# Cross attention and routed experts on one core: final pad places, another order of the first blocks, scatter in two parts, five unread products

**Trace summary.** One profiled execution on the slowest core, in us unless ns is written; L12 is line 12 of the kernel. 1 busy time (PEld: TensorE's weight loads), 2 busy tenths in 40 slices (PEclk: granted clock), 3 DMA queues, 4 the chain that ended last, 5 costly groups with the idle time before them and its releaser, 6 DMA issues.

```text
span 446.4 us, 9206 instructions
## 1 busy us (share of the span) xinstructions
PE 376.4 (84%) x2713; PEld 293.1 (66%) x2714; DVE 256.5 (57%) x694; ACT 214.1 (48%) x342; POOL 166.1 (37%) x174
## 2 busy tenths in 40 slices
PE   5547895988898888879968899679899999999990
PEld 3424654665565655645634489669899999999980
DVE  4547566689879897986586665273323333233230
ACT  2520563567555656643343577513444444454440
POOL 5020162634707466350151304353433433433432
PEclk9856898999989999995675899969999999999997
DMA  6599279394955949284050622964343333334340
GB/s 196 122 221 150 52 226 213 112 171 160 202 184 139 217 144 208 73 217 144 1 208 9 200 85 61 270 155 75 48 73 55 50 59 54 49 64 57 58 59 4
DMA packets 67516, 54.05 MB, mean 121 GB/s; under 512 B 11898, under 2 KB 64394, under 8 KB 67466
## 3 DMA queue, kind: packets, MB, share of 16 engines
q1 hardware_dynamic: 60076, 44.82, 40.8%
q0 software_dynamic: 7008, 8.43, 11.4%
q10 hardware_dynamic: 400, 0.40, 0.3%
HBM read 32.89 MB, written 21.18 MB: 121 GB/s over the span
## 4 chain that ended last, share of the span: by engine, by line
PE 53%; DVE 19%; DMA 12%; issue 6%; SPq 4%; POOL 2%; ACT 2%; POOLq 0%; DVEq 0%
PE bank L1006 18%; PE bank L1017 8%; DVE NEG L1145 7%; PE bank L857 5%; PE bank L961 5%; PE bank L932 4%; DMA out<-CTt,GG 3%; PE bank L893 3%; DMA wf<-qparts_d 3%; PE bank L836 2%; PE bank L945 2%; DMA GG<-slots 2%; DVE R L1182 2%; PE bank L866 2%; PE bank L904 2%
## 5 line engine op out<-in xcount | busy, mean ns | idle before, releaser
L1006 PEld LDWEIGHTS bank<-CX,KS 128*128 128x128 f32 x912 | 108.2, 193 | 4.4 <-issue 1.7
L1145 DVE TENSOR_REDUCE NEG<-bank 128x2 f32<-128x512 f32 x128 | 86.1, 685 | 41.6 <-PE bank L932 39.9
L1006 PE MATMUL bank<-CX,KS 128*128 128x128 f32 x912 | 109.1, 276 | 0.7 <-issue 0.6
L743 ACT ACTIVATE PR<-bank 128x512 f32<-128x512 f32 x128 | 73.2, 592 | 58.1 <-PE bank L945 57.5
L647 POOL DMA_INDIRECT out<-CTt,GG x38 | 58.9, 1551 | 100.5 <-DMA out<-CTt,GG 60.3
L783 ACT ACTIVATE KS<-wf 128x1536 f32 x40 | 59.2, 1484 | 43.5 <-PE bank L1006 42.5
L1017 PE MATMUL bank<-wp,QF 128*128 x228 | 57.5, 389 | 8.0 <-DVE CTt L1394 8.0
L932 PE MATMUL bank<-KS,wf 99*128 99x256 bf16 x224 | 45.8, 291 | 21.7 <-DVE NEG L1145 11.4
L1380 DVE COPY CX<-bank 128x256 f32<-128x256 f32 x39 | 16.6, 424 | 74.5 <-PE bank L986 74.5
L584 POOL DMA_INDIRECT slots<-R,slot x32 | 32.4, 1013 | 50.8 <-DVE slot L1251 41.3
L1017 PEld LDWEIGHTS bank<-wp,QF 128*128 128x128 f32 x228 | 41.1, 194 | 13.0 <-issue 8.8
(11 more groups left out here) (170 smaller groups left out, 470.1 us busy)
## 6 DMA issues: line engine op xcount, KB each, us to landing
wf<-in_L_ffn_c_fc SPq DMA_DIRECT2D x8, 768.0 KB, 5.5
XG<-slots SPq DMA_DIRECT2D x40, 128.0 KB
slots<-pad_row SPq DMA_DIRECT2D x8, 387.0 KB, 3.5
kparts_d<-KP SPq DMA_DIRECT2D x8, 384.0 KB, 2.5
KS<-kparts_d SPq DMA_DIRECT2D x8, 384.0 KB
KS<-kparts_d SPq DMA_DIRECT2D x24, 128.0 KB
qparts_d<-QP SPq DMA_DIRECT2D x8, 384.0 KB, 3.8
wp<-in_L_ffn_c_proj SPq DMA_DIRECT2D x8, 384.0 KB, 5.1
```

What stands on the lines that cost most here:

```text
L743: act.activation(PR[:, s % NPROB, :], STB[s % 2][:], ACT.Exp).then_inc(exp_done, 1)
L1006: ins = pe.matmul(bank[2 + 2 * u + g][:, c * P:(c + 1) * P], UP[u][:, (k * 2 + g) * FF + c * P:(k * 2 + g) * FF + (c + 1) * P], XTG[:, u, ...
L1145: dve.tensor_reduce(NEG[:, n % 2, t, 2 * hp:2 * hp + 2], MXB[m % 2][:].rearrange("p (i s) -> p i s", i=2), AX.X, ALU.max, negate=True).the ...
```

**Timings so far.**

| what | value |
|---|---|
| median of three runs | 446.92 us (445.7 to 449.64) |
| profiled execution: time, span | 448.35 us, 446.4 us |
| PE, DVE, ACT, POOL busy | 84%, 57%, 48%, 37% |
| SyncE issues, pad rows | x8, 387.0 KB each |
| attention's last logits and values end, blocks begin | near 258 us |
| hidden products of blocks 5 and 6 begin | 283.16, 295.64 us |
| hidden products of blocks 9 and 10 begin | 309.63, 315.30 us |
| longest wait of the weighing for its gates | 8.71 us, until 291.50 us |

**Task.**

```python
# x, ctx: (8, 256, 256) f32; 16 heads of 16; 8 experts, two per row
x = x + xattn(layernorm(x), ctx, ctx, mask, Wq, bq, Wk, bk, Wv, bv, Wo, bo)
# ffn on layernorm(x), 2048 rows:
scores = softmax(xf @ w_gate); weights, idx = top_k(scores, 2)
# each row goes to its two experts, at most 1024 rows to one
h = einsum('ecd,edf->ecf', exp_x, c_fc)      # 256 -> 768
a, g = split(h, 2); h = silu(a) * g
exp_out = einsum('ecf,efd->ecd', h, c_proj)  # 384 -> 256
x = x + sum over the two experts of gathered * weight
```

**Patch.** Pad rows are written from the final counts instead of those before the last batch, 128 per expert instead of 384, and are issued between the loads of blocks 8 to 11 instead of around block 6; the count product ahead of the last batch goes. The gates of block 3 are loaded before block 6. GpSimd adds blocks 0 and 1, not block 0 alone, before it scatters the second-last batch. In attention each scatter is cut in two, and its parts wait for value products. The vector engine's units for residual, statistics, normalization and split are moved, as is `NM0`. Five products of `wk` with the last context, written to a bank that nobody reads, are put into iterations 5 and 6. In the first blocks weighing goes ahead of routing, and the routing of the last two batches is spread over later steps.

```diff
-REGION = CAP + 3 * P
+REGION = CAP + P
...
-    "NM0": 10, "NM1": 2, "PF": 3, "V": 4, "WO": 6, "X2": 12, "LG": 13, "BO": 12,
+    "NM0": 11, "NM1": 2, "PF": 3, "V": 4, "WO": 6, "X2": 12, "LG": 13, "BO": 12,
...
-    "split 0": 7, "split 1": 0, "product 0": 13, "product 1": 2, "turn": 3, "slots": 5,
-    "residual": 8, "stats2": 9, "stats1": 10, "normalize2": 11, "choice": 14, "counted": 15,
+    "split 0": 9, "split 1": 0, "product 0": 13, "product 1": 2, "turn": 3, "slots": 5,
+    "residual": 7, "stats2": 8, "stats1": 11, "normalize2": 10, "choice": 14, "counted": 15,
...
+UNREAD = {(B - 3, 9): 0, (B - 3, 11): 1, (B - 2, 0): 2, (B - 2, 9): 3, (B - 2, 11): 4}
...
-                row = sp.value_load(pad_at[0:1, e:e + 1], min_val=0, max_val=XROWS - 3 * P)
-                sp.dma_start(slots[bass.ds(row, 3 * P), :].rearrange("(n p) f -> p n f", p=P),
-                             pad_row[:].unsqueeze(1).broadcast_to([P, 3, RW])).then_inc(slots_padded, 16)
+                row = sp.value_load(pad_at[0:1, e:e + 1], min_val=0, max_val=XROWS - P)
+                sp.dma_start(slots[bass.ds(row, P), :], pad_row[:]).then_inc(slots_padded, 16)
...
             load_block(5, 1)
-            sp.wait_ge(pad_at_ready, 1)
-            for e in range(0, 3):
-                pad_expert(e)
+            load_gates(3, 1)
             load_block(6, 0)
-            for e in range(3, 6):
-                pad_expert(e)
-            load_gates(3, 1)
-            for e in range(6, E):
-                pad_expert(e)
             for t in range(7, AHEAD):
                 load_block(t, t % 2)
                 load_gates(t - 3, (t - 3) % 2)
+                if t == AHEAD - 4:
+                    sp.wait_ge(pad_at_ready, 1)
+                for e in range(2 * (t - AHEAD + 4), 2 * (t - AHEAD + 5)) if t >= AHEAD - 4 else ():
+                    pad_expert(e)
...
+            def rows_of_values(count):
+
+                pool.wait_ge(av_done, count)
...
                 if 0 <= it - 2:
-                    scatter(it - 2)
+                    scatter_begin(it - 2)
+                    rows_of_values(UNITS // QUAD * it + 1)
+                    scatter_rows(it - 2, 0)
                 if 0 <= it - 1:
                     layernorm2(it - 1)
+                if 0 <= it - 2:
+                    rows_of_values(UNITS // QUAD * it + 2)
+                    scatter_rows(it - 2, 1)
                 if 0 <= it:
                     add_output_bias(it)
             add_output_bias(B - 1)
-            scatter(B - 3)
+            scatter_begin(B - 3)
+            rows_of_values(UNITS // QUAD * (B - 1))
+            scatter_rows(B - 3, 0)
+            rows_of_values(UNITS // QUAD * (B - 1) + 1)
+            scatter_rows(B - 3, 1)
...
-            add_block(0, 0)
+            for t in range(2):
+                add_block(t, t % 2)
             scatter(B - 2)
-            for t in range(1, 4):
+            for t in range(2, 4):
                 add_block(t, t % 2)
-            pool.wait_ge(slots_padded, 16 * (E + 1))
             scatter(B - 1)
...
+                elif kind == "UNREAD":
+                    pe.wait_ge(ct_ready, B)
+                    dst = take_bank(kind, n)
+                    for c in range(KC):
+                        for k in range(KC):
+                            ins = pe.matmul(dst[:, c * S:(c + 1) * S], wk[:, k, c * P:(c + 1) * P], CTt[:, 1, k, :],
+                                            start=k == 0, stop=k == KC - 1)
+                    ins.then_inc(misc_ready, 1)
...
             normalize2(B - 1)
+            weigh(0, 0)
             route_choice(B - 2)
             route_counted(B - 2)
-            weigh(0, 0)
-            route_gates(B - 2)
             rows_copy(3, 1)
             gated(2, 0)
+            weigh(1, 1)
+            route_gates(B - 2)
             route_slots(B - 2)
-            pad_places()
-            weigh(1, 1)
-            step(3, 1)
+            rows_copy(4, 0)
+            gated(3, 1)
             route_choice(B - 1)
             route_counted(B - 1)
-            step(4, 0)
+            weigh(2, 0)
+            rows_copy(5, 1)
+            gated(4, 0)
+            weigh(3, 1)
             route_gates(B - 1)
             route_slots(B - 1)
             rest_counts()
```

More of the change, by code:

```diff
@@ L87 @@
 LAST_MISC = {0: [("PF", B - 3)], 1: [("NM1", B - 1)], 3: [("CNT", KNOWN)], 6: [("WO", B - 2)]}
-TAIL_MISC = [("X2", B - 2), ("WO", B - 1), ("LG", B - 2), ("PF", B - 2), ("CNT", B - 1), ("X2", B - 1),
+TAIL_MISC = [("X2", B - 2), ("WO", B - 1), ("LG", B - 2), ("PF", B - 2), ("X2", B - 1),
              ("LG", B - 1), ("PF", B - 1), ("CNT", B)]
@@ L124, in misc_at @@
         pieces.append(("BO", 0))
+    if (it, unit) in UNREAD:
+        pieces.append(("UNREAD", UNREAD[it, unit]))
     return pieces + [(kind, it + rel) for kind, rel in MISC_PLAN if unit == AT[kind] and 0 <= it + rel]
@@ L569, in layernorm2, with scatter_begin @@
                 pool.tensor_tensor(rs2[:, q, :], rs2[:, q, :], mhalf[:], ALU.pow).then_inc(rs2_ready, 1)
-            def scatter(n):
+            def scatter_begin(n):
                 q = n % 2
@@ L581, in scatter, with scatter_rows @@
                 pool.wait_ge(slot_ready, n + 1)
+            def scatter_rows(n, t):
+                for k in range(TOPK):
+                    pool.indirect_dma_start(
+                        slots, bass.IndirectOffsetOnAxis(ap=slot[:, n % 2, t, k:k + 1], axis=0),
+                        R[:, n % 2, t, k, :], None, bounds_check=E * REGION - 1, oob_is_err=False).then_inc(scattered[n % 2], 16)
+            def scatter(n):
+                scatter_begin(n)
                 for t in range(TB):
[L583 to L586, removed]
+                    scatter_rows(n, t)
+            def rows_of_values(count):
+                pool.wait_ge(av_done, count)
             def ones_rows():
@@ L825, in take_bank @@
                 k = MISC_NO[kind, n]
-                if k >= 2:
+                if k >= 2 and MISC_ORDER[k - 2][0] != "UNREAD":
                     before_kind, m = MISC_ORDER[k - 2]
-                    count = {"LG": TB * (m + 1), "CNT": 1 if m == KNOWN else 2}.get(before_kind, m + 1)
+                    count = {"LG": TB * (m + 1), "CNT": 1}.get(before_kind, m + 1)
                     pe.wait_ge(EVACUATED[before_kind], count)
@@ L1047, in _ @@
             misc("PF", B - 2)
-            misc("CNT", B - 1)
             down(1, 1)
@@ L1296, in ahead_table @@
                 blocks_table(taken_incl[:], taken[:, 0:E], 0, AHEAD, None, ahead_ready)
[L1298 to L1305, removed]
             def rest_counts():
@@ L1311, in rest_counts @@
                 link(dve.tensor_scalar(cnt[:], misc_bank("CNT", B)[:, 0:E], float(CAP), None, ALU.min))
+                dve.scalar_tensor_tensor(out=pad_at[:], in0=expert_no[:], scalar=float(REGION), in1=cnt[:],
+                                         op0=ALU.mult, op1=ALU.add).then_inc(pad_at_ready, 1)
                 link(dve.tensor_tensor(cmp8[:], cnt[:].unsqueeze(2).broadcast_to([P, E, E]), blk_lim[:], ALU.is_gt))
@@ L1350, in _ @@
                         stats2_of(it - 1)
+                    if u == AT["normalize2"] and 0 <= it - 1:
+                        normalize2(it - 1)
                     if u == AT["stats1"] and 3 <= it + 4 < B:
@@ L1354, in _ @@
                         bias_columns()
-                    if u == AT["normalize2"] and 0 <= it - 1:
-                        normalize2(it - 1)
                     if u == AT["BO"] and it == 0:
```

**After the run.** Run time went down by 3.1%.

The changed kernel takes 432.9 us (median of ten runs, 428.21 to 436.46) beside 447.82 us for the kernel before on the same chips: a ratio of 0.9685, 95% interval 0.9635 to 0.9736. The forecast was 431 us, from 423 to 440. The profiled execution took 434.67 us with a span of 432.7 us.

The account below looks back on a forecast made before the run. It took two stretches as setting the end: first expert blocks, held by block 3's weighing waiting for gates, and attention, where the clock falls without projections. Sum: 446.9 - 8 - 5 - 4 + 1 = 431 us, between 423 and 440.

Parts of the forecast that it names:

- The first blocks: First expert blocks: loading block 3's gates before any pads moves its weighing from 291.50 to about 283 us; 8 us kept.
- after that the blocks run at the matrix engine's own pace: Expert blocks after block 3's earlier weighing: the matrix engine alone sets their pace, so 8 us count as kept.
- The unread products: Attention without projections left: five unread products, about 1.99 us each, stand where the clock fell; 5 us back, net.
- mostly in idle time of the matrix engine: Attention: the five unread products, each costing about a key product's 1.99 us, fall mostly where the matrix engine is idle.
- if the clock stays at its upper level: Attention after the projections, where the granted clock fell from 1.00 to 0.67: condition for the 5 us net gain.
- The normalization away from the bias addition: Attention: the 2.61 us normalization beside GpSimd's bias addition, and a like stretch of the scatter, are moved apart; 4 us gained.
- 4 us over the iterations: Attention iterations: total gain claimed from moving apart the normalization and bias addition, and a like stretch of the scatter.
- The late half of the last early scatter: Before the first expert block: half of this scatter waits for a value product, starting that block about 1 us later.

**Why the prediction came out right, and which terms were wrong.**

The main cause of the gain, by the medians and the traces, is the scatter of routed rows cut in two, which lets GpSimd do the small steps of the second layernorm between the parts. With only that edit on top of the new order of the first blocks the kernel took 435.92 us; with the first blocks alone, 444.55; with the vector engine's new units in its stead, 444.01; the kernel before took 449 to 450 us on the two chips of these runs. The ratios to the kernel before give the two parts 5.0 us instead of the 8.6 of the medians.

- **The first blocks, forecast at 8 us.** The gates of block 3 stood behind pad transfers; with them ahead, its weighing stopped waiting (it stands 24.7 us after the start of block 0, where it stood 32.8 us after), and blocks 0 to 6 ran 8.1 us quicker, as forecast. But the step "after that the blocks run at the matrix engine's own pace" failed. From block 6 to block 12 it was 31.7 us instead of 28.3, and 4.7 us were kept (60.6 us for 65.3). With the first blocks alone changed, the median fell by about 5 us (449.92 to 444.55), but the ratio to the kernel before, 0.9812, gives 8.5, so that it is the traces that show the loss: 60.4 to 62.5 us from block 0 to block 12 in every kernel with the new order. The gap ahead of block 7 stands where VectorE makes the table of the remaining blocks, from 280.30 to 284.49 us, before the copy that block 7 needs. Ahead of block 12 the weighing of block 9 stood idle for 5.00 us, for gates that were loaded behind the wait for all pads. With that load moved ahead of the wait the sum stayed at 60.4 us: in the chain of that run the rows of block 12, loaded behind the same wait at 304.45 us, held the block. What the wait for the pads costs, which are now written later, no run shows.
- **The unread products, forecast at 5 us.** The clock did rise, from 0.67 to 0.93 in the stretch after the projections end, but not because of them. With the products taken out it was 0.87 there, 0.89 behind it, and the time was 432.34 us. They act as a substitute for the new order, not as an addition to it: in the old order they took the median from 444.55 to 439.25 us (the intervals of the ratios, 0.9812 and 0.9762, overlap) and 6.2 us off the two iterations without projections, and in the new order these iterations are 2.5 to 4.2 us longer with them. So the step "mostly in idle time of the matrix engine" failed there. In the step "if the clock stays at its upper level" I gave the clock to the products alone. But it also stayed higher where the wait for the normalization was shorter, with no products: 0.76 and 0.72 in the two iterations with 4.3 us of that wait, 0.93 and 0.82 with 1.4 us. In the trace before, TensorE was busy for 2.18 of the 4 us from 196 us on, and the clock stood at 0.72 in the next 4 us and at 0.50 in those behind. That the wait is what lowers the clock is inferred from such rows.
- **The normalization away from the bias addition, forecast at 4 us.** The mechanism was right and the size was not. The step that fell short is "4 us over the iterations": the two-part scatter and the new units together were worth 12.2 us without the products (444.55 to 432.34). I had counted the slow instructions, and neither the 8.3 us for which TensorE's transposes waited behind them nor the clock lost with that: of the 7.1 us that the two-part scatter alone took off the two iterations without projections, the faster pairs account for 2.8. Nor had I seen that moving the normalization to an earlier unit does nothing alone, since its input came late from GpSimd. On what makes the pair slow, the Trainium skill, "SBUF — State Buffer", section "Who interferes with whom", says that a tensor_scalar in a two-port mode and a GpSimd instruction exclude each other for a whole instruction. The traces agree in the times: 0.73 us for the pair alone, 1.40 to 2.62 beside the bias addition; where it took 2.51 us, from 150.18 us on, the bias addition (150.13, 1.25 us) and the next tensor_tensor of GpSimd (151.35, 1.20 us) both fell into it. That the pair ran in a two-port mode no trace here shows.
- **The late half of the last early scatter, forecast at 1 us lost.** Nothing to speak of was lost. The second part did wait for a value product, 1.62 us until 238.78 us, but from the second division of the second-last batch's product to block 0 it was 14.4 us before (244.28 to 258.67) and 14.5 after (234.84 to 249.29).

So the forecast of 431 us was met in part by luck: a term three times too small stood against two that were too large. What the new units gain in an iteration, on top of the two parts, is given back at another place. Iterations of 25.5 us became 24.4, but two took 27.4 and 28.1 us, in which the logits waited for a transfer of row maxima: the chain of the changed kernel has

```profile
199.73 5.18 DMA wf<-NMT
```

at a time when the transfers were dense (a DMA share of 1.12 from 200 to 204 us).

**What to carry to other kernels.**

A small step that a fast engine needs should not stand behind long issues in a slow engine's queue: look for it before moving the consumer, since an earlier consumer only waits longer. When a clock is low behind a wait, price the wait and the clock together, and take out the wait first; work added to hold the clock may then be worth nothing. Terms that act on the same stretch do not add, so test each with the others there and not there.

**What the runs showed that I had not expected.**

The clock came back with no products added: in the stretch after the projections the granted clock was 0.74 with the old attention, and 0.93 with the two-part scatter alone. And two traces with the same code in attention differ: from the second division of the first batch's product to block 0 it was 175.6 us in the kernel before and 171.8 with only the blocks changed. A single trace of this kernel tells such parts to no better than 4 us.
